# A decoder layer on one core: GpSimd waits behind each inverse root for VectorE's normalisation

### What is the reference?

```python
def _layernorm(x, axis=-1, eps=1e-05):
    m = jnp.mean(x, axis=axis, keepdims=True)
    v = jnp.var(x, axis=axis, keepdims=True)
    return (x - m) / jnp.sqrt(v + eps)
...
        # self attention, with an ALiBi bias
        scores = jnp.einsum('bqhd,bkhd->bhqk', Q, K) * scale
        scores = scores + _alibi_bias(S, H, x.dtype)[None]
        attn = jax.nn.softmax(scores, axis=-1)
        out = jnp.einsum('bhqk,bkhd->bqhd', attn, V).reshape(B, S, D)
        return out @ Wo + bo
...
        # cross attention: the softmax goes over the queries
        sm = jnp.einsum('nlhd,nshd->nlhs', q, k) / math.sqrt(D)
        sm = jax.nn.softmax(sm, axis=1)
        attn = jnp.einsum('nlhs,nshd->nlhd', sm, v).reshape(N, L, H * D)
        return attn @ Wo + bo
...
    x = _layernorm(x + _L0_attn_ref(x, ...), axis=-1)
    x = _layernorm(x + _L0_xattn_ref(x, ctx_1024, ctx_1024, ...), axis=-1)
    x = _layernorm(x + _L0_ffn_ref(x, ...), axis=-1)
```

### What was edited?

Behind each inverse root GpSimd waits until VectorE has written the normalised rows of the same sequence: `x1_done` counts `norm_self`, `x2_done` counts `norm_cross`. GpSimd's next operation in its list is `normalise_probs(n5, 1)` behind k = 0 and `normalise_values(n2, 3)` behind k = 1. No operation is added or taken away.

```diff
@@ -598,6 +598,7 @@
 
                 pool.wait_ge(var_done[k], n.times(1, 1))
                 pool.tensor_tensor(rstd[k][:], vare[k][:], half[0:L, :], ALU.pow).then_inc(rstd_done[k], 1)
+                pool.wait_ge((x1_done, x2_done)[k], n.times(1, 1))
 
             def add_output_bias(n):
 
```

### Where does the old version spend its time?

The page is one execution under the profiler, slowest core; times in us unless marked ns, Lnnn a source line. Parts: engine busy times, 40 slices in busy tenths (PEclk is TensorE's granted clock), DMA queues, the critical chain, the costliest instruction groups (busy, mean ns, idle before and its releaser), DMA issues. The chain is left out here.

```text
span 1159.7 us, 28563 instructions
## 1 busy us (share of the span) xinstructions
PE 1002.5 (86%) x7826; PEld 853.9 (74%) x7826; DVE 948.6 (82%) x1983; ACT 900.1 (78%) x3030; POOL 532.3 (46%) x588
## 2 busy tenths in 40 slices
PE   1468999999989999899998999999759999897698
PEld 1357777777777777787777778777529988786698
DVE  6346889888898889998889888899754579899598
ACT  1367999899988989889998898898544589654795
POOL 0122455454554545545455454565420047677243
PEclk9879999999999999999999999999979999999799
DMA  5136666666666666666656666665500000000133
GB/s 171 47 115 172 183 177 180 175 181 186 166 177 173 190 167 172 175 176 180 184 166 178 173 187 167 172 178 146 159 13 1 1 1 0 1 1 0 53 103 99
DMA packets 138146, 149.15 MB, mean 129 GB/s; under 512 B 17283, under 2 KB 137827, under 8 KB 138089
## 3 DMA queue, kind: packets, MB, share of 16 engines
q1 hardware_dynamic: 136128, 148.04, 45.7%
q10 hardware_dynamic: 1960, 0.42, 0.3%
HBM read 94.47 MB, written 53.94 MB: 128 GB/s over the span
## 5 line engine op out<-in xcount | busy, mean ns | idle before, releaser
L576 POOL TENSOR_TENSOR Ph<-Px 125x448 f32<-125x448 f32 x128 | 147.2, 1150 | 170.7 <-ACT Px L686 170.7
L667 ACT ACTIVATE Ps<-score,nmax_s 112x112 f32<-112x112 f32 x512 | 174.8, 399 | 10.6 <-DVE nmax_s L861 10.6
L678 ACT ACTIVATE Px<-score,nmax_h 125x112 f32<-125x112 f32 x512 | 172.5, 370 | 0.4 <-DVE nmax_h L854 0.3
L593 POOL TENSOR_TENSOR Vn<-Vx,rZc 125x128 f32<-125x128 f32 x192 | 75.9, 402 | 182.5 <-DVE rZc L842 182.5
L854 DVE TENSOR_REDUCE nmax_c<-score 125x8 fp32r<-125x896 f32 x128 | 138.8, 1085 | 21.0 <-PE score L1138 20.0
L686 ACT ACTIVATE Px<-score 125x896 f32<-125x896 f32 x128 | 117.5, 918 | 17.5 <-PE score L1149 9.4
L1138 PE MATMUL score<-QxS,KxS 96*125 96x224 f32 x768 | 127.7, 290 | 3.9 <-DMA QxS<-Qx_parts 2.0
L667 ACT ACTIVATION_READ_ACCUMULATOR Ps<-score,nmax_s 112x1 f32 x512 | 129.5, 253 | 0.0
L583 POOL TENSOR_TENSOR Ps<-Ps,rZs 112x896 f32<-112x896 f32 x64 | 107.7, 1682 | 42.5 <-DVE rZs L899 42.4
L1196 PE MATMUL work<-ident,Ps 112*112 112x112 f32 x512 | 75.6, 273 | 57.2 <-DVE Kx L883 52.6
L1138 PEld LDWEIGHTS score<-QxS,KxS 96*125 96x125 f32 x768 | 103.3, 191 | 22.3 <-issue 11.0
(11 more groups left out here) (225 smaller groups left out, 3111.6 us busy)
## 6 DMA issues: line engine op xcount, KB each, us to landing
KxS<-Kx_parts SPq DMA_DIRECT2D x192, 187.5 KB, 3.4
Kx_parts<-Kx SPq DMA_DIRECT2D x64, 375.0 KB, 4.0
ctx_in<-in_ctx SPq DMA_DIRECT2D x32, 375.0 KB
KsS<-Ks_parts SPq DMA_DIRECT2D x192, 56.0 KB, 2.2
QsS<-Qs_parts SPq DMA_DIRECT2D x96, 112.0 KB, 3.0
QxS<-Qx_parts SPq DMA_DIRECT2D x192, 56.0 KB, 3.3
Ks_parts<-Ks SPq DMA_DIRECT2D x32, 224.0 KB, 1.9
Qs_parts<-Qs SPq DMA_DIRECT2D x32, 224.0 KB, 3.1
```

Source lines behind the costliest of these rows:

```text
L576: pool.tensor_tensor(Ph[p][:], Px[u % NPX][:, :, 0:L // 2], Px[u % NPX][:, :, L // 2:L], ALU.add)\
L593: pool.tensor_tensor(Vn[u % NPX][:], Vx[n.par][:, c, P * t:P * (t + 1)].rearrange("s (h e) -> s h e", h=OCT), rZc[u % NPX][:].rearrange("s ...
L667: ins = act.activation(Ps[:, g, :], score[slot][0:L, h // QUAD, (h % QUAD) * L:(h % QUAD + 1) * L], ACT.Exp, bias=nmax_s[:, g:g + 1], accu ...
L678: ins = act.activation(Px[u % NPX][:, h, :], score[SLOT_OF[f"C{u}"]][0:C, h // QUAD, (h % QUAD) * L:(h % QUAD + 1) * L], ACT.Exp, bias=max ...
```

### What were the times without the change?

| | before |
|---|---|
| median of 3 runs | 1163.14 us (1162.52 to 1168.79) |
| the profiled execution | 1161.52 us, span 1159.7 us |
| busy: TensorE, VectorE, ScalarE, GpSimd | 1002.5, 948.6, 900.1, 532.3 us |
| mean granted TensorE clock | 0.962 of full speed |

### What was expected?

It took no single engine to bound the attention step. Of each 1.80 us TensorE stop 0.3 was let be lost, so 1.5 us x 28 steps = 42 us gained, giving 1121 us, between 1108 and 1140.

### Faster or slower?

New time over old: 0.9538, so faster.

| | before | after |
|---|---|---|
| median | 1162.83 us (4 runs) | 1109.18 us (4 runs, 1107.5 to 1111.27) |
| ratio after / before | | 0.9538 (95% interval 0.9489 to 0.9587) |
| span of the profiled execution | 1159.7 us | 1107.1 us |
| busy: TensorE, VectorE, ScalarE, GpSimd | 1002.5, 948.6, 900.1, 532.3 us | 998.3, 892.4, 891.2, 533.8 us |

A forecast was written before the change was run, and what follows sets the result against it.

The forecast's parts named there:

- The norm of 0.47 us: VectorE's first normalisation in each attention step: with GpSimd held back it takes 0.47 us in place of 2.31.
- the end of TensorE's 1.80 us stop: TensorE's stop before the first transposed probabilities, waiting for VectorE to empty the cross keys' bank: 1.80 us, nearly gone.
- the new wait of VectorE for the halves: GpSimd's halves end at about 419.2, VectorE wants them at 418.53: it stands some 0.7 us, off TensorE's path.
- The second wait: Behind the second root: free, as GpSimd stands idle there anyway until a reciprocal VectorE makes after the second normalisation.
- the 0.3 us of each 1.80 us stop: Part of TensorE's stop let be lost, since TensorE and ScalarE are then near full; 1.5 us per step remains.
- The 23.08 us of TensorE: TensorE's busy time in the 24.90 us attention step, beside ScalarE's 22.71 and VectorE's 22.54.
- The count of 28: Number of attention steps taken to gain 1.5 us each, 42 us in all.

### Why was the prediction right in its mechanism and short in its size?

**The main cause.** The time fell because VectorE's first layer normalisation no longer runs beside an operation of GpSimd that reads SBUF. The norm takes two inputs from SBUF, the on-chip memory (the rows and the broadcast inverse root). Beside GpSimd's scaling and halving it took 2.31 us; beside nothing, or beside a memset, it takes 0.47. With the wait behind the first root alone the kernel took 1108.07 us, with the wait behind the second alone 1169.34 (before, on that chip: 1167.68). With both waits and an extra multiplication of GpSimd put ahead of the first, it took 1132.01, and with a memset of about the same length in its place 1111.49. The Trainium skill says this in "SBUF — State Buffer", section "Who interferes with whom": a VectorE instruction with two SBUF inputs contends with a GpSimd instruction that reads SBUF, and not with one that only writes it. These runs agree on both halves of what GpSimd does, with 1.22 us beside the multiplication and 0.47 us beside the memset. No run changed the number of the norm's inputs, but the trace of the kernel before has an operation of VectorE with one input from SBUF, the sum over the halves. It took 0.61 us with GpSimd idle, and 0.61 us inside an addition of GpSimd that reads SBUF (start, duration, engine, operation):

```profile
404.87 0.61 DVE L834 TENSOR_REDUCE Zc<-Ph 125x8 f32<-125x448 f32 x1
...
411.52 0.72 POOL L606 TENSOR_TENSOR xb<-x_in,abo 112x256 f32<-112x256 f32 x1
411.58 0.61 DVE L834 TENSOR_REDUCE Zc<-Ph 125x8 f32<-125x448 f32 x1
```

The norms' total shows the size. These are the groups of the first norm by line (count, total busy us, mean ns of one), of before, of after and of the run with the extra multiplication:

```profile
L942 DVE SCALAR_TENSOR_TENSOR x<-r,mv,rstd 112x256 f32<-112x256 f32 x32 | 66.9, 2090 | 0.0
```

```profile
L943 DVE SCALAR_TENSOR_TENSOR x<-r,mv,rstd 112x256 f32<-112x256 f32 x32 | 15.2, 476 | 0.0
```

```profile
L951 DVE SCALAR_TENSOR_TENSOR x<-r,mv,rstd 112x256 f32<-112x256 f32 x32 | 38.3, 1197 | 0.0
```

Before to after the norms lose 51.7 us and the median 53.7; from the run with the extra multiplication to that with the first wait alone they lose 23.1 us (38.3 less 15.2, as in both kernels without it) and the time 23.9. A held norm cost the kernel nearly its whole length, as the norm stands ahead of the low part of the cross keys, which TensorE waited for with nothing else to do. These are the first transposed probabilities on TensorE, before and after (count, total busy us, mean ns, and the idle time ahead of them with what ended it):

```profile
L1196 PE MATMUL work<-ident,Ps 112*112 112x112 f32 x512 | 75.6, 273 | 57.2 <-DVE Kx L883 52.6 <-POOL Ps L583 4.6
```

```profile
L1197 PE MATMUL work<-ident,Ps 112*112 112x112 f32 x512 | 72.8, 266 | 7.3 <-POOL Ps L583 4.5 <-DVE Kx L884 2.8
```

The wait for the keys (`Kx`) fell from 52.6 to 2.8 us, so by 49.8, which is most of the gain. With the extra multiplication it was 24.0 us, 21.2 more than with the first wait alone. That 51.7 and 53.7 lie so close together is in part chance: TensorE's clock also changed, to the good and to the bad, as told below.

**What was foreseen rightly.** The norm of 0.47 us, the end of TensorE's 1.80 us stop, and the new wait of VectorE for the halves (0.7 us foretold, 0.80 in the step shown, 22.6 us in all, off TensorE's path) came as said. The second wait cost nothing: GpSimd's next operation still starts behind the reciprocal that VectorE makes after the second norm, and the profile now only names another releaser for much the same idle time (5.06 us in a step of before, 4.88 in one of after).

**What was mis-sized.** The forecast was a gain of 42 us and the measured one is 53.7; 1109.2 us lies near the lower end of the range from 1108 to 1140 us. The term that failed is the 0.3 us of each 1.80 us stop that was given up because TensorE and ScalarE "are then near full". Nothing was lost: a step fell by 1.78 us. The 23.08 us of TensorE behind that term had been read from a window of 24.90 us cut by eye, nearly a microsecond longer than the step. From norm to norm two steps in a row of the kernel before took 24.18 and 23.90 us with 22.35 and 22.11 us of TensorE's work, so there was room for all of the stop, and TensorE at 22.46 of 22.47 us in a step of the kernel after shows that the room was just enough. Given up were 0.3 us in each of 28 steps, 8.4 us; 1.80 us in 28 steps would have been 50.4 us, and the wait fell by 49.8. The count of 28 was short, as the trace of the kernel before has 31 such stops, some of them below 1.80 us.

**What the forecast had left out.** From the first to the last of the 32 first norms the time fell from 742.3 to 684.4 us, so by 57.9, which is 8.1 more than the stops. TensorE's busy time for the 5992 matmuls of that stretch fell too, from 684.8 to 676.2 us, at a mean granted clock of 0.98 before and 1.00 after. Behind the first two steps of the pipeline, in which the clock was below 1.00 too, are four steps of before with a lower clock, one of them here beside its neighbour (columns: length, busy time of TensorE, its weight loads, VectorE, ScalarE and GpSimd, granted clock, DMA):

```profile
222.11:247.53 25.42, 23.60 (x200) 19.89 (x199) 21.64 (x51) 21.80 (x90) 12.45 (x17) 0.93 0.61 170
247.53:271.72 24.19, 22.36 (x200) 18.58 (x199) 21.72 (x51) 21.87 (x90) 12.48 (x17) 1.00 0.63 177
```

The same 200 matmuls took 1.24 us more in it, some 5 us for the four. In one of them the granted clock was 0.50 (1.2 GHz) from 420.2 to 423.5 us, soon after TensorE's stop. After, the granted clock of the stretch from 160 to 766 us was 1.00 against 0.99 before (160 to 823 us). About 4 us came back at the end of attention, between the last first norm and the last norm of all, before and after:

```profile
823.37:861.72 38.35, 26.49 (x206) 16.11 (x198) 26.19 (x65) 21.47 (x82) 16.44 (x25) 0.89 0.27 75
```

```profile
766.18:808.60 42.42, 32.38 (x206) 19.51 (x198) 25.84 (x66) 21.59 (x82) 16.51 (x25) 0.70 0.25 68
```

The engines do the same work there, TensorE at a lower granted clock (0.70 against 0.89), for 32.38 us in place of 26.49. The rest, 1.2 us, was lost ahead of the first norm and behind attention, which leaves the 52.6 us between the two spans. Why the clock differs in these stretches was not tried and stays open. Behind the first two steps, the run with the second wait alone, which keeps the 1.80 us stops, has seven slow steps, and the runs with stops of 0.7 us or with none have no such step; that the stops brought on the slow steps fits this, but is not shown.

### What carries over to other kernels?

When one VectorE operation takes several times as long as another of its form, look at what GpSimd does in that stretch: if it ends a fixed moment after GpSimd's operations (0.28 us here), that is a sign that it was held off and that most of its "busy" time is a wait; a run without the overlap decides. Where the held operation stands ahead of what another engine waits for and GpSimd has room, one semaphore wait that starts GpSimd's reading behind it can win back nearly the whole hold, as it did here. To size such a gain, cut the window from one operation to the same one of the next step, not by eye.

### What did the runs show of the hardware that was not expected?

A held VectorE operation does not always get its turn when the GpSimd operation that holds it ends. In 24 of the 32 steps of the kernel before, the norm, due while the scaling ran, was passed over once more by the halves that followed without a gap, and took 2.31 us. In four others it came in between, as here:

```profile
755.93 1.68 POOL L583 TENSOR_TENSOR Ps<-Ps,rZs 112x896 f32<-112x896 f32 x1
...
756.67 1.30 DVE L942 SCALAR_TENSOR_TENSOR x<-r,mv,rstd 112x256 f32<-112x256 f32 x1
...
757.57 1.39 POOL L576 TENSOR_TENSOR Ph<-Px 125x448 f32<-125x448 f32 x1
```

There the norm took 1.30 us and the halves 1.39 in place of 1.13, so this time GpSimd seems to have been the one that waited. What decides between the two was not settled. The Trainium skill, in "SBUF — State Buffer", section "SBUF: two separate sides", calls the ports of SBUF that VectorE and GpSimd share an exclusive lock, which whichever starts first keeps for its whole instruction. The 0.26 us by which the halves grew in this step agree with it, if the norm got the ports first here. In the 24 steps the norm's record begins 0.90 us ahead of the halves', and the halves still went first, so the order in which the records begin does not tell who gets the ports.
